# A two-layer graph network: counting mask read from PSUM, attention product in four parts, gather lead of five batches

**Profile.** The page is one execution under the profiler, slowest core; times in us unless marked ns, Lnnn a source line. Parts: engine busy times, 40 slices in busy tenths (PEclk is TensorE's granted clock), DMA queues, the critical chain, the costliest instruction groups (busy, mean ns, idle before and its releaser), DMA issues. The chain is left out here.

```text
span 3452.1 us, 111423 instructions
## 1 busy us (share of the span) xinstructions
PE 2797.7 (81%) x41360; PEld 2009.5 (58%) x41360; DVE 2894.3 (84%) x7797; ACT 2684.3 (78%) x6469; POOL 2489.2 (72%) x1973
## 2 busy tenths in 40 slices
PE   3799899898988999889886587787787787787666
PEld 2577777777777777777775244344344344443555
DVE  5688888888888888888885588888888888888998
ACT  3688888898888888888884577777777777777886
POOL 7777777777777877777774578888888888887100
PEclk9899999999999999999997799999999999999898
DMA  8644444444444444444443433333333333332786
GB/s 264 185 84 86 85 88 83 84 86 86 84 85 84 87 85 86 83 88 84 83 83 57 117 40 40 41 40 41 41 40 40 41 40 41 40 40 35 248 320 247
DMA packets 353644, 311.84 MB, mean 90 GB/s; under 512 B 61544, under 2 KB 315261, under 8 KB 352871
## 3 DMA queue, kind: packets, MB, share of 16 engines
q0 software_dynamic: 150528, 128.58, 26.4%
q1 hardware_dynamic: 200028, 180.36, 16.5%
q10 hardware_dynamic: 2954, 1.61, 0.2%
HBM read 156.06 MB, written 128.47 MB: 82 GB/s over the span
## 5 line engine op out<-in xcount | busy, mean ns | idle before, releaser
L486 POOL DMA_INDIRECT hg<-in_x,gather_idx x784 | 800.4, 1021 | 238.9 <-issue 237.9
L1467 PE MATMUL psum<-w_rel,hTs 128*128 128x512 f32 x784 | 402.8, 639 | 135.0 <-DVE own_sc L898 101.3
L1467 PE MATMUL psum<-w_rel,hTd 128*128 128x512 f32 x784 | 398.7, 633 | 120.2 <-DVE own_sc L898 89.1
L519 POOL DMA_INDIRECT hg<-x,g_idx x392 | 391.7, 999 | 132.2 <-issue 121.4
L1092 ACT COPY k_blk<-psum 32x1024 f32<-32x1024 f32 x392 | 393.7, 1004 | 81.0 <-PE psum L1301 73.4
L1079 ACT COPY a_blk<-a_turned 32x1024 f32<-32x1024 f32 x392 | 408.9, 1043 | 9.5
L1467 PEld LDWEIGHTS psum<-w_rel,hTs 128*128 128x128 f32 x784 | 138.5, 196 | 322.0 <-DVE own_sc L898 141.0
L1467 PEld LDWEIGHTS psum<-w_rel,hTd 128*128 128x128 f32 x784 | 136.6, 194 | 303.5 <-DVE own_sc L898 129.7
L1351 PE MATMUL psum<-a_blk,vT 128*32 128x128 f32 x6272 | 192.8, 274 | 135.1 <-issue 135.0
L1158 ACT ACTIVATE deviation<-mv,eps_col 128x4 f32<-128x4 f32 x98 | 29.2, 298 | 332.2 <-DVE mv L827 332.2
L1351 PEld LDWEIGHTS psum<-a_blk,vT 128*32 128x32 f32 x6272 | 169.0, 110 | 155.8 <-issue 155.8
(11 more groups left out here) (225 smaller groups left out, 8501.0 us busy)
## 6 DMA issues: line engine op xcount, KB each, us to landing
m_dense<-m_strip SPq DMA_DIRECT2D x1568, 32.0 KB
agg<-b_self SPq DMA_DIRECT2D x98, 256.0 KB
x<-in_x SPq DMA_DIRECT2D x20, 1250.0 KB
hg<-in_x,gather_idx POOLq DMA_INDIRECT x784
hg<-x SPq DMA_DIRECT2D x24, 512.0 KB, 7.5
k_blk<-x SPq DMA_DIRECT2D x13, 512.0 KB, 6.4
own_sc<-agg SPq DMA_DIRECT2D x13, 512.0 KB, 5.2
hg<-x,g_idx POOLq DMA_INDIRECT x392
```

Source lines behind the costliest of these rows:

```text
L486: nc.gpsimd.indirect_dma_start(hg[:, 2 * J * v + s, :], None, x, bass.IndirectOffsetOnAxis(ap=gather_idx[:, b, s:s + 1], axis=0)).then_inc ...
L519: nc.gpsimd.indirect_dma_start(hg[:, J * q + j, :], None, x1, bass.IndirectOffsetOnAxis(ap=g_idx[:, J * q + j:J * q + j + 1], axis=0)).the ...
L1467: last = nc.tensor.matmul(y[:, 512 * a:512 * (a + 1)], r_T[u][:, P * j:P * (j + 1)], w_rel[:, 4 * a:4 * (a + 1), :].rearrange("p r o -> p ...
```

**Starting point.**

| what | value |
|---|---|
| profiled execution, time beside span | 3453.85 us, span 3452.1 us |
| busy PE / DVE / ACT / POOL | 81% / 84% / 78% / 72% |
| stage 1, 500 to 1500 us: busy PE / DVE / ACT / POOL | 90% / 86% / 87% / 79% |
| stage 2, 2050 to 3000 us: busy PE / DVE / ACT / POOL | 79% / 87% / 73% / 81% |
| `earlier`, one product of 512 (L766; stage 2: L866) | 0.67 us (0.68 us) |
| `a_tok`, one product of 1024 (L718) | 1.22 us |
| one gather (L486) / one scatter (L502) | 1.02 us / 1.64 to 1.69 us |
| period of a batch in stage 1, near 1000 us | 17.7 us |

**Computes.**

```python
# 50000 nodes of 128 features, 50000 edges
h = relu(layernorm(x))
q, k, v = h[src] @ Wq.T + bq, h[dst] @ Wk.T + bk, h[dst] @ Wv.T + bv     # 8 heads of 32
attn = softmax(einsum('ehd,egd->ehg', q, k) / sqrt(32))                  # within one edge
msg = einsum('ehg,egd->ehd', attn, v).reshape(-1, 256) + edge_emb[edge_type_3]
x = x + segment_sum(msg @ Wo.T + bo, src)
h = relu(layernorm(x))
hr = einsum('nd,rdo->rno', h, weight)                                    # 8 relations
x = x + relu(segment_sum(hr[edge_type_8, src], dst) + h @ self_loop_weight + bias)
```

**Patch.** In both edge stages `earlier` is computed by four operations of 128 columns, straight from the key rows in PSUM, with an equality against the edge's own key and a product with the triangle `lower`; before, it was one product of `same` with `lower`. In the first stage these operations stand ahead of `type_hot`; in the second, TensorE waits for them before it writes the next key rows. The product of the probabilities with the own-edge mask is split into four of 256 columns. LAST_LEAD goes from 6 to 5.

```diff
--- before.py
+++ after.py
@@ -363,7 +363,7 @@
         ON_ACT = 7
         MOMENTS_AHEAD = 9
         SCALES_AHEAD = 3
-        LAST_LEAD = 6
+        LAST_LEAD = 5
         TYPE_LOADS = 6
         COPIES = 20
         PREP_STEPS = 35
@@ -715,8 +715,11 @@
                                         ).then_inc(soft, 1)
                 dve.wait_ge(soft, 8 * b + 7)
 
-                nc.vector.tensor_tensor(av, pr[:].rearrange("p g h -> p (g h)").unsqueeze(2).to_broadcast([P, G * H, EG]),
-                                        own, ALU.mult).then_inc(soft, 1)
+                for part in range(4):
+                    of = slice(G * H // 4 * part, G * H // 4 * (part + 1))
+                    last = nc.vector.tensor_tensor(av[:, of], pr[:].rearrange("p g h -> p (g h)")[:, of].unsqueeze(2
+                                                   ).to_broadcast([P, G * H // 4, EG]), own[:, of], ALU.mult)
+                last.then_inc(soft, 1)
 
             def queries(b):
 
@@ -758,13 +761,14 @@
                 nc.vector.tensor_tensor(same[:], ps_a[:, 0:512].rearrange("p (j e) -> p j e", j=J),
                                         edge_f[:, 0:J].unsqueeze(2).to_broadcast([P, J, P]), ALU.is_equal
                                         ).then_inc(same_ready, 1)
+                for j in range(J):
+                    last = nc.vector.scalar_tensor_tensor(earlier[:, j, :], ps_a[:, P * j:P * (j + 1)],
+                                                          edge_f[:, j:j + 1], lower[:], ALU.is_equal, ALU.mult)
+                last.then_inc(earlier_ready, 1)
                 if is_past(b, 1):
                     dve.wait_ge(o_psum, b)
                 nc.vector.tensor_scalar(type_hot[:], ps_a[0:TR, 512:1024], type_of_row[:], None, ALU.is_equal
                                         ).then_inc(hot_ready, 1)
-                dve.wait_ge(same_ready, b + 1)
-                nc.vector.tensor_tensor(earlier[:], same[:], lower[:].unsqueeze(1).to_broadcast([P, J, P]), ALU.mult
-                                        ).then_inc(earlier_ready, 1)
                 dve.wait_ge(earlier_ready, b + 1)
                 nc.vector.tensor_reduce(count[:], earlier[:], AX.X, ALU.add).then_inc(count_ready, 1)
                 dve.wait_ge(count_ready, b + 1)
@@ -862,9 +866,10 @@
                 nc.vector.tensor_tensor(r_across[u][:], ps_e[:].rearrange("p (k i e) -> p k i e", i=2, e=P)[:, :, 0],
                                         by_pair[:, :, 1].unsqueeze(2).to_broadcast([P, J // 2, P]), ALU.is_equal
                                         ).then_inc(across2, 1)
-                dve.wait_ge(same2, b + 1)
-                nc.vector.tensor_tensor(earlier[:], r_same[u][:], lower[:].unsqueeze(1).to_broadcast([P, J, P]),
-                                        ALU.mult).then_inc(earlier2, 1)
+                for j in range(J):
+                    last = nc.vector.scalar_tensor_tensor(earlier[:, j, :], ps_e[:, P * j:P * (j + 1)],
+                                                          r_edge[u][:, j:j + 1], lower[:], ALU.is_equal, ALU.mult)
+                last.then_inc(earlier2, 1)
                 dve.wait_ge(across2, b + 1)
                 nc.vector.tensor_reduce(pair_count[:], r_across[u][:], AX.X, ALU.add).then_inc(pair_counted, 1)
                 dve.wait_ge(earlier2, b + 1)
@@ -1451,6 +1456,7 @@
                 if is_past(b, 1):
                     pe.wait_ge(same2, b)
                     pe.wait_ge(across2, b)
+                    pe.wait_ge(earlier2, b)
                 for j in range(J):
                     last = key_rows(ps_e[:, P * j:P * (j + 1)], r_parts[u], j)
                 last.then_inc(rows2_psum, 1)
```

**After the run.** The kernel now needs 1.3% more time.

The changed kernel took 3498.05 us (median of four runs, 3496.27 to 3510.82) against 3462.38 us for the kernel before (four runs, 3457.2 to 3463.96). The ratio is 1.0127, with a 95% interval of 1.0107 to 1.0147. The medians lie 36 us apart, the ratio stands for 44 us, and 8 us had been forecast. The profiled execution took 3496.27 us, its span 3494.5 us, 42.4 us more than before.

What follows compares the result with a forecast made beforehand. A ScalarE and TensorE loop bounds the first stage up to about 1620 us, then GpSimd; 7.4 us of scatters plus 3.7 us of waits, less some 3 us of slack, gives +8 us: 3470 us predicted, range 3453 to 3484 us.

Steps and rivals of the forecast that it cites:

- The period of a batch stays at its pace: First stage: 0.6 us more VectorE work fits its 1.02 us wait, the 1.0 us later type mask TensorE's 1.49 us.
- What moves the end is the lead: End of first stage: last gather goes behind four more scatters (7.4 us) and eight longer waits (3.7 us).
- Slack of some 3 us behind the last gather: Bodies behind the last gather: slack absorbs some 3 us of about 11 us of delay, leaving +8 us.
- The two VectorE changes as pure cost, hidden: First stage, VectorE: counting mask costs about 0.4 us more, four products some 0.2 us more, fitting into idle time.
- The second stage hides the added work: Second stage: GpSimd never waits longer than 0.3 us for anything, so 0.4 us more of VectorE is hidden.
- The strongest way to the other side: End of first stage: gathers hide one batch's 16 us of scatters, late gather absorbed; 8 us sooner, 3455 us.

**Why the prediction was wrong.**

The changed kernel was forecast to lose 8 us and lost 36 (by the medians, 3498.05 against 3462.38 us). The main cause of the slowdown is the lead of five batches, by which the gathers run ahead of the scatters at the end of the first stage. With the lead alone put back to six the changed kernel took 3441.71 us, 0.5% less than the kernel before, with its span 57.8 us shorter than with five; with five alone in the kernel before it took 3520.99 us, 1.8% more. So, by the traces, the change is a loss of about 56 to 58 us from the lead and a gain of about 16 us from the two other parts (the second stage began at 1908.59 us before, at 1892.47 us with both and a lead of six, at 1948.76 us with a lead of five). In the kernel before, without the two other parts, the same lead cost 65 us.

- **The period of a batch stays at its pace: held.** The mask and the four products cost VectorE 0.45 and 0.21 us more a batch, the mask of edge types came later, and all of it went into idle time: 18.14 us a batch before and 18.13 us after, from batch 53 to 87.
- **"What moves the end is the lead": held as the place, failed in the mechanism.** This is the step that failed: the prediction moved the last gather back once, behind four more scatters and eight longer waits, 7.4 + 3.7 = 11 us, took 3 us off, and had 8 us. It carried over from the kernel before that GpSimd waits for little but its own issue until the last gather, which was rightly read there (1620 to 1813 us). With five batches of lead that ceases to hold. GpSimd's order is fixed, and a scatter waits for the sums of its batch (its messages added up by key, copied out by ScalarE); the gathers of the batch five ahead stand behind that scatter; the body that makes the next sums first waits for the moments of just that batch, the mean and variance of its gathered rows. The delay is therefore paid again in each batch while this ring is closed: steps of 20 us growing to 28.7 us instead of 17.7 us, and the last batch's moments came 54.3 us later than with a lead of six. The stretch from the sums of batch 92 to those of 93 took 29.1 us: 1.6 us to the first scatter, 15.3 us of scatters and gathers to the last gather, 2.6 us to the moments, 9.6 us to the next sums, of which some 1.3 us (an estimate) is TensorE's lower clock. With six batches of lead the same ring runs to the sums after the next, so by an estimate its 29.1 us stand against two batches, 2 x 17.7 = 35.4 us, and in that trace no moments waited for gathers.
- **Slack of some 3 us behind the last gather: failed, but did not decide.** From the moments of batch 97 to the second stage's first gather took 95.6 us before and 97.2 us after: the delay passed on whole.
- **The two VectorE changes as pure cost, hidden: failed.** The prediction saw only VectorE's time. While the old products ran, 512 and 1024 wide with both tensors in SBUF, some of GpSimd's gathers and scatters took longer: the mean gather took 1025 ns in the kernel before and 984 ns after. In the kernel before, GpSimd fell behind and VectorE waited 23.0 us for the gathers of ten batches at the end of the stage; with both parts and a lead of six it waited for none there, while at batch 81 the two kernels were still within 1 us of each other. Each part alone, with a lead of six, made the kernel faster as well: 3447.81 us with the mask, 3444.97 us with the products, against 3455.88 us. With the products alone the way was another in part: 12.1 us had been gained by batch 81, by a shorter batch, and VectorE still waited 17.8 us for gathers at the end. So the freed gathers explain the gain of both parts together, but most of that of the products alone stays unexplained.
- **The second stage hides the added work: held.** It and the third stage took 1543.5 us before and 1545.7 us after.
- **The strongest way to the other side, late gathers filling the waits of one batch's scatters, 8 us sooner: did not come.** The filling did take place, but the scatters themselves started later, each behind its sums, so the stage ended 40.2 us later and not 8 us sooner. (Without gathers in between, the scatters of the kernel before stand 3.5 to 4.6 us apart, not 3.6 to 4.1 us.)

On the held gathers the Trainium skill, "SBUF — State Buffer", section "Who interferes with whom", says that an operation of VectorE with two SBUF inputs contends with a GpSimd instruction that reads SBUF, and that one with at most one SBUF input, outside certain modes, does not. By that rule the mask read from PSUM should free GpSimd, and the trace agrees: during the mask product 12 gathers and scatters of 247 were held before, none of 251 after (800 to 1195 us). The four products of 256 still have both inputs in SBUF, and there short holds remain: in the changed kernel the longest beside them took 0.2 us more than usual. That a port is what they wait for is the page's statement; the runs show the coincidence, and that it goes when either product is changed.

What stays open: with the mask alone no batch at the end waited for gathers, yet the second stage began 7.2 us later than with both parts (1899.72 and 1892.47 us), and with the products alone the batch got shorter throughout the stage; neither was followed up. Each of these rests on one trace.

**What to carry to other kernels.**

Where one engine issues both the loads ahead and the stores behind in a fixed order, a lead counted in batches has an edge: follow the ring from store to load to the work that makes the next store, and count how many batches it spans. While the round trip is shorter than the batches it spans, the load is hidden; once it is longer, as here with 29.1 us against one batch of 17.7 us, each batch takes the whole round trip, so the excess must be multiplied by the batches in the ring and not added once. And an operation of VectorE should be priced with what it does to GpSimd's gathers while it runs: here two forms of the same products that cost VectorE 0.45 and 0.21 us more a batch made the kernel faster.

**What the runs showed of the hardware.**

- Unhindered, a gather's issue on GpSimd took 0.95 to 0.99 us with 0.30 us in front. While VectorE ran a 512-wide product of two tensors in SBUF it took up to 2.03 us, and a scatter up to 2.61 us for 1.62 (kernel before, 800 to 1195 us). With the 1024-wide product of the probabilities and the mask read from PSUM a gather took up to 1.89 us in the same stretch; with that product split into four of 256 as well, none of 251 gathers and scatters was held by more than 0.25 us.
- Four 128-wide operations from PSUM with a per-partition scalar took 1.12 us together, 341 ns each alone; four products of 256 took 1.43 us, 418 ns each alone, against 1.22 us for one of 1024.
- In the last rounds of the ring TensorE's granted clock fell to 0.79 (1823 to 1852 us), and eight matmuls soon after an idle time of 8.52 us took 1.92 us for 1.06 us near 1010 us; with a lead of six it stayed at 1.00 from 1636 to 1797 us.
